# DLRM tower on one core: grams of single samples in four column quarters of TensorE, and another order of the head

### What is the reference?

```python
combined = concatenate([dense[:, None, :], e], axis=1)         # 2048 x 27 x 128; e[:, f] = tbl_f[ids[:, f]]
gram = einsum('bfd,bgd->bfg', combined, combined)
z = concatenate([dense, gram[:, iu, ju]], axis=1)              # iu, ju: upper triangle, 351 pairs
h = concatenate([z, dense], axis=1)                            # 607 columns
h = maximum(h @ W1 + b1, 0); h = maximum(h @ W2 + b2, 0)       # 512, then 256 columns
y = h @ W3                                                     # 2048 x 1
```

### Which lines change?

A gram instruction takes one sample instead of two: 26 columns by 26, every second number of a row of ET, so that the elements are 8 bytes apart. Four samples go to the four quarters of the PSUM partitions. A gram step now takes 64 samples (before 32), and ScalarE alone copies its products out; the mask and VectorE's masked copy are gone. In the head, the loads of ids stand between those of the tables, VectorE builds one-hot matrices and splits tables in another order, the matmuls of the first lookups wait for the rounded part of a table and only then for its remainder, with all instructions of the rounded part of a chunk ahead of those of the remainder (in all lookups), and a lookup now stands ahead of a gram step.

```diff
-    PAIR = 2
-    M = PAIR * (F - 1)
-    LANE = P // 2
-    MT = LANE + M
+    M = F - 1
+    LANE = P // GROUP
+    MT = P - LANE + M
-    G_SIZE = 8
+    G_SIZE = 16
+    HEAD_IDS = {1: 1, 3: 2, 5: 3, 7: 4}
...
-            steps += grams[i:i + 1] + hots[i:i + 1]
+            steps += hots[i:i + 1] + grams[i:i + 1]
...
+            def load_next_oidx(n):
+                if n >= ID_RING:
+                    d, fill = divmod(n - ID_RING, HOT_FILLS)
+                    m = chunk_number(d, FILL_LAST[fill])
+                    sp.wait_ge(hot_full[m % RING], m // RING + 1)
+                load_oidx(n)
...
                 if h == 2:
-                    load_oidx(1)
                     load_dense(0)
-            for n in range(2, ID_RING):
-                load_oidx(n)
+                if h in HEAD_IDS:
+                    load_next_oidx(HEAD_IDS[h])
...
                 if d == 0 and k0 == 0:
-                    pe.wait_ge(lo_ready, t + 1)
+                    pe.wait_ge(hi_ready, t + 1)
                 pe.wait_ge(hot_full[m % RING], m // RING + 1)
-                for i in range(many):
-                    for tab in (tab_hi, tab_lo):
+                for tab in (tab_hi, tab_lo):
+                    if d == 0 and k0 == 0 and tab is tab_lo:
+                        pe.wait_ge(lo_ready, t + 1)
+                    for i in range(many):
...
-                    for q in range(GROUP // PAIR):
-                        two = ET[:, tile % ET_RING, j, q].rearrange("p f s -> p (f s)")
+                    for q in range(GROUP):
                         gram = nc.tensor.matmul(psG[g % 2][q * LANE:q * LANE + M, a * M:(a + 1) * M],
-                                                two[:, 0:M], two[:, PAIR:], start=True, stop=True)
+                                                ET[:, tile % ET_RING, j, q // 2, 0:M, q % 2],
+                                                ET[:, tile % ET_RING, j, q // 2, 1:F, q % 2],
+                                                start=True, stop=True)
...
-            def empty_gram_first(d, i):
+            def empty_gram(d, i):
                 g = gram_number(d, i)
                 act.wait_ge(G_full[g % 2], g // 2 + 1)
-                nc.scalar.copy(gram_rows(d, i), gram_samples(g, 0)).then_inc(G_first[g % 2], 1)
+                nc.scalar.copy(gram_rows(d, i),
+                               psG[g % 2][0:MT, 0:G_SIZE * M].rearrange("p (a f) -> p a f", a=G_SIZE)
+                               ).then_inc(G_out[g % 2], 1)
...
-            def empty_gram(d, i):
-                g = gram_number(d, i)
-                dve.wait_ge(G_first[g % 2], g // 2 + 1)
-                mine = second[0:MT, :].bitcast(i32).unsqueeze(2).to_broadcast([MT, G_SIZE, F - 1])
-                nc.vector.copy_predicated(gram_rows(d, i), mine, gram_samples(g, 1)).then_inc(G_out[g % 2], 1)
...
+            for psum in psG:
+                nc.vector.memset(psum[:, :], 0.0).then_inc(G_cleared, 1)
             dve.wait_ge(row_int_ready, len(K_KINDS))
...
             for m in range(RING):
                 build_one_hot(m)
-            split_table(0)
-            split_table(1)
-            for psum in psG:
-                nc.vector.memset(psum[:, :], 0.0).then_inc(G_cleared, 1)
+                if m % 2:
+                    split_table(m // 2)
...
                     if step[0] == "hot":
+                        m = chunk_number(step[1], step[2]) + RING
+                        if m < DUOS * CHUNKS:
+                            build_one_hot(m)
                         if step[1] == 0 and step[2] % 2 == 0 and built_tables < NS:
                             split_table(built_tables)
                             built_tables += 1
-                        m = chunk_number(step[1], step[2]) + RING
-                        if m < DUOS * CHUNKS:
-                            build_one_hot(m)
```

More of the change, by code:

```diff
@@ L126, in steps_of @@
             first, second = layers(SUPERS - 1, 0)[-3:], layers_of(h)
-            return (grams[:2] + first[:1] + grams[2:] + first[1:2] + second[:2] + first[2:] + second[2:])
+            return (grams[:1] + first[:1] + grams[1:] + first[1:2] + second[:2] + first[2:] + second[2:])
         turns = turns_of(h)
@@ L189, in dlrm_program @@
         E = sb("E", [P, SLOTS, 4, D], f32)
-        ET = sb("ET", [P, ET_RING, TILE_J, 2, F, PAIR], f32)
+        ET = sb("ET", [P, ET_RING, TILE_J, 2, F, 2], f32)
         tab_hi = sb("tab_hi", [P, sum(TABLE_K), D], f32r)
@@ L197, in dlrm_program @@
         ident = sb("ident", [P, P], f32)
-        second = sb("second", [P, 1], f32)
         S = sb("S", [P, P, F - 1], f32)
@@ L247, in dlrm_program @@
         zeroed, ident_ready, row_id_ready = sem("zeroed"), sem("ident_ready"), sem("row_id_ready")
-        row_int_ready, second_ready = sem("row_int_ready"), sem("second_ready")
+        row_int_ready = sem("row_int_ready")
         hi_ready, lo_ready = sem("hi_ready"), sem("lo_ready")
@@ L253, in dlrm_program @@
         bank_full, bank_out = sems("bank_full", BANKS), sems("bank_out", BANKS)
-        G_full, G_first, G_out = sems("G_full", 2), sems("G_first", 2), sems("G_out", 2)
+        G_full, G_out = sems("G_full", 2), sems("G_out", 2)
         G_cleared = sem("G_cleared")
@@ L344, in _ @@
                         n = step[1] * HOT_FILLS + FILL_LAST.index(step[2]) + ID_RING
[L345 to L348, removed]
+                        if max(HEAD_IDS.values()) < n < DUOS * HOT_FILLS:
+                            load_next_oidx(n)
                             if n == HOT_FILLS + 1:
@@ L510, in copy_out @@
             return nc.scalar.copy(sbuf, psum) if eng is nc.scalar else nc.vector.tensor_copy(sbuf, psum)
-        def gram_samples(g, q):
-            return psG[g % 2][0:MT, 0:G_SIZE * M].rearrange("p (a f s) -> p a f s", a=G_SIZE, s=PAIR)[:, :, :, q]
         def gram_rows(d, i):
@@ L525, in empty_columns @@
                 at = block[0] - COLUMNS[b][0]
[L526 to L529, removed]
+                turned = bank[rows, at * P:(at + n) * P].rearrange("p (c s f) -> p s c f", c=n, s=GROUP)
+                copied = copy_out(eng, turned[:, :, :, 0:high],
+                                  U[rows, :, base:base + n * high].rearrange("p s (c f) -> p s c f", c=n))
             copied.then_inc(emptied, 1)
@@ L572, in empty_gathered @@
                         bank[:, i * P:(i + many) * P].rearrange(
-                            "p (f j h s) -> p f j h s", f=many, h=2, s=PAIR))
+                            "p (f j h s) -> p f j h s", f=many, h=2, s=2))
                 copied.then_inc(emptied, 1)
@@ L580, in place_dense @@
                                             dense[:, d % 2, half * P:(half + 1) * P].rearrange(
-                                                "p (j h s) -> p j h s", h=2, s=PAIR))
+                                                "p (j h s) -> p j h s", h=2, s=2))
                 placed.then_inc(dense_out, 1)
@@ L592, in empty_hot @@
                         psB[bank][:, 0:many * DUO].rearrange(
-                            "p (f t j h s) -> p t f j h s", f=many, t=2, h=2, s=PAIR)[:, half])
+                            "p (f t j h s) -> p t f j h s", f=many, t=2, h=2, s=2)[:, half])
                 copied.then_inc(bank_out[bank], 1)
-            def empty_gram_first(d, i):
+            def empty_gram(d, i):
                 g = gram_number(d, i)
                 act.wait_ge(G_full[g % 2], g // 2 + 1)
-                nc.scalar.copy(gram_rows(d, i), gram_samples(g, 0)).then_inc(G_first[g % 2], 1)
+                nc.scalar.copy(gram_rows(d, i),
+                               psG[g % 2][0:MT, 0:G_SIZE * M].rearrange("p (a f) -> p a f", a=G_SIZE)
+                               ).then_inc(G_out[g % 2], 1)
             def round_pairs(u, piece, kp):
@@ L628, in _ @@
                     elif step[0] == "gram":
-                        empty_gram_first(step[1], step[2])
+                        empty_gram(step[1], step[2])
                     elif step[0] == "C" and on_scalar(step[3]):
@@ L700, in _ @@
                             built_tables += 1
-                        m = chunk_number(step[1], step[2]) + RING
-                        if m < DUOS * CHUNKS:
-                            build_one_hot(m)
-                    elif step[0] == "gram":
-                        empty_gram(step[1], step[2])
                     elif step[0] == "C" and not on_scalar(step[3]):
```

### What does the profiler show before the change?

The page is one execution under the profiler, slowest core; times in us unless marked ns, Lnnn a source line. Parts: engine busy times, 40 slices in busy tenths (PEclk is TensorE's granted clock), DMA queues, the critical chain, the costliest instruction groups (busy, mean ns, idle before and its releaser), DMA issues.

```text
span 393.6 us, 9369 instructions
## 1 busy us (share of the span) xinstructions
PE 353.2 (90%) x4074; PEld 312.5 (79%) x4074; DVE 237.4 (60%) x276; ACT 127.1 (32%) x311; POOL 263.6 (67%) x280
## 2 busy tenths in 40 slices
PE   0735899986899999999999999999999999999997
PEld 0735789975798889787997888787997889688777
DVE  3836989985566657565767657476666647313231
ACT  2340434432144314232344323222343223134231
POOL 5785877777777777777777777777777777750000
PEclk9995999999899999999999999999999999999999
DMA  7994493332332323432332323432333323210000
GB/s 175 255 242 131 104 307 85 100 108 59 87 99 78 79 66 97 121 94 68 95 81 79 81 67 97 133 82 68 95 87 84 81 53 83 54 48 3 2 2 0
DMA packets 19843, 36.70 MB, mean 93 GB/s; under 512 B 6389, under 2 KB 9077, under 8 KB 19802
## 3 DMA queue, kind: packets, MB, share of 16 engines
q0 software_dynamic: 8704, 17.84, 18.1%
q1 hardware_dynamic: 11098, 18.26, 16.9%
HBM read 36.07 MB, written 0.01 MB: 92 GB/s over the span
## 4 chain that ended last, share of the span: by engine, by line
PE 73%; POOL 11%; DMA 7%; issue 5%; SPq 2%; DVE 1%; ACT 0%
PE psB L387 28%; PE psG L413 12%; POOL E L296 11%; PE psB L466 9%; PE psB L473 7%; PE psB L373 7%; DMA oidx<-hot_idx 6%; PE psB L459 4%; PE psB L426 4%; PE psB L480 2%; SPq L316 2%; PE psB L442 2%; DMA E<-tbl,gidx 1%; DVE one_hot L649 0%; ACT ET L590 0%
## 5 line engine op out<-in xcount | busy, mean ns | idle before, releaser
L296 POOL DMA_INDIRECT E<-tbl,gidx x272 | 262.8, 966 | 87.4 <-issue 81.4
L649 DVE TENSOR_TENSOR one_hot<-oidx,psR 125x1024 fp32r<-125x1024 int32 (+1 forms) x152 | 176.8, 1189 | 87.3 <-PE psB L387 73.1
L387 PE MATMUL psB<-one_hot,tab_hi 125*128 125x256 f32 x592 | 161.0, 306 | 24.5 <-DVE one_hot L649 12.4
L387 PE MATMUL psB<-one_hot,tab_lo 125*128 125x256 f32 x592 | 150.9, 289 | 0.0
L387 PEld LDWEIGHTS psB<-one_hot,tab_hi 125*128 125x128 f32 x592 | 116.8, 197 | 28.0 <-issue 25.7
L387 PEld LDWEIGHTS psB<-one_hot,tab_lo 125*128 125x128 f32 x592 | 117.1, 198 | 0.7 <-issue 0.5
L413 PE MATMUL psG<-ET 128*52 128x52 f32 x2048 | 62.0, 214 | 6.0 <-issue 4.6
L570 ACT COPY ET<-psB 128x512 f32<-128x512 f32 (+3 forms) x80 | 44.3, 574 | 71.5 <-PE psB L373 71.4
L413 PEld LDWEIGHTS psG<-ET 128*52 128x52 f32 x2048 | 54.5, 128 | 15.2 <-issue 8.7
L373 PE MATMUL psB<-ident,E 128*128 128x128 f32 x272 | 43.0, 281 | 6.4 <-DMA E<-tbl,gidx 6.4
L599 ACT COPY S<-psG 116x208 f32<-116x208 f32 x64 | 21.3, 334 | 69.3 <-PE psG L413 60.8
(11 more groups left out here) (41 smaller groups left out, 156.0 us busy)
## 6 DMA issues: line engine op xcount, KB each, us to landing
oidx<-hot_idx SPq DMA_DIRECT2D x32, 256.0 KB
E<-tbl,gidx POOLq DMA_INDIRECT x272
ET<-tbl SPq DMA_DIRECT2D x3, 448.0 KB
dense<-dense_pairs SPq DMA_DIRECT2D x8, 128.0 KB, 4.4
oidx<-hot_idx SPq DMA_DIRECT2D x8, 128.0 KB
Zd<-dense_rows SPq DMA_DIRECT2D x4, 256.0 KB, 2.7
UH<-tbl SPq DMA_DIRECT2D x2, 448.0 KB
S<-tbl SPq DMA_DIRECT2D x2, 448.0 KB
```

What stands on the lines that cost most here:

```text
L296: nc.gpsimd.indirect_dma_start(E[:, n % SLOTS, i, :], None, gathered[feature_and_tile(n, i)[0]], bass.IndirectOffsetOnAxis(ap=gidx[:, 4 * ...
L387: product = nc.tensor.matmul(bank[:, t % 2 * DUO:(t % 2 + 1) * DUO], tab[0:ROWS_P, TABLE_BASE[t] + k0 + i, :], one_hot[0:ROWS_P, m % RING, ...
L649: nc.vector.tensor_tensor(one_hot[0:ROWS_P, m % RING, 0:many], ids, rows, ALU.is_equal).then_inc(hot_full[m % RING], 1)
```

### How long did it take before?

| | |
|---|---|
| time, median of 3 runs (lowest to highest) | 394.43 us (392.61 to 400.87) |
| profiled execution: its own time, its span | 395.37 us, 393.6 us |
| TensorE matmuls busy | 353.2 us (90%), 4074 |
| GpSimd busy | 263.6 us (67%) |
| VectorE busy | 237.4 us (60%) |
| ScalarE busy | 127.1 us (32%) |
| TensorE in the page's 40 slices, in tenths | 0735899986899999999999999999999999999997 |
| TensorE, gram line: busy | 62.0 us in 2048 instructions |
| VectorE, masked copy of the grams: busy | 25.2 us in 64 |

### What was predicted before the run?

TensorE was taken to bound the kernel after the head, GpSimd's gathers close behind and then setting the pace: 394.4 - 12 - 1.3 - 1 = 380 us, 8 times in 10 between 373 and 397.

### What happened to the run time?

The edit cost 3.5% of the run time.

The change made the kernel slower: 407.82 us (median of 10 runs, 406.01 to 410.12) against 394.23 us before, a ratio of 1.035 with a 95% interval of 1.032 to 1.038. The profiled execution, whose rows are shown here, has a span of 409.7 us (before 393.6 us); with 411.54 us it is one of the longer ones of the change, 3.7 us above the median.

The account below looks back on a forecast made before the run.

Parts of the forecast that it names:

- 26 columns take 35 ns alone and 8.8 ns with four quarters side by side, so 4096 take 36 us, 22 us less: TensorE's grams: if four quarters overlap as two do, the 4096 new instructions take 36 us instead of 58.
- The head is worth up to 9 us: In the head, VectorE idled 9.03 us for the third load of ids; moving it earlier saves up to 9 us.
- The last transposes come 12 us earlier, then the gathers set the pace: 380 us: At the end: last transposes 12 us earlier, gram fills behind save 1.3 us, GpSimd's slot waits 1 us less: 380 us.
- The strongest way to the other side: Rival: 26-column gram instructions still 28.4 ns, so 116 us, 58 more, less 9: 443 us; slower by over 2%: 0.15.

### Why was the prediction wrong?

The main cause is that TensorE runs out of instructions. The change replaces 2048 gram instructions by 4096 that are three times as fast, and they are used up faster than the next ones are fetched. In the change TensorE stands still 17 times, for 0.2 to 2.0 us and 20.5 us in sum, inside the gram steps or right behind them, always at the same place of a block of 256 instructions and until 1.2 to 1.6 us after a packet of 256 has landed; the kernel before has no such stop. That is more than the 13.6 us by which the change is slower. Grams that need 39 us take 74.5 us, 13.2 us more than the 61.3 us of before. Of these 36 us, 18 are such stops, 9 are short pauses at other places inside the steps, and most of the rest are waits right behind a step, for ScalarE's copy of its products or for gathered rows.

Two runs bear it out. Slower instructions cost nothing: with all 4096 of them put on two quarters of the array, each taking 14.4 ns instead of 9.4, the kernel took 407.84 us, as long as the change itself with 407.82, and its stops of this kind fell to 12.1 us. And with two of four samples left out, 2048 instructions of the same form in the same order of steps, no such stop was left and the time was 383.22 us.

*26 columns take 35 ns alone and 8.8 ns with four quarters side by side, so 4096 take 36 us, 22 us less.* The rate was about right: where nothing is missing, 128 take 1.21 us, 9.4 ns each, 39 us in all. Whether the distance of 8 bytes between the elements has a share in the 0.6 ns above the forecast was not tried. The Trainium skill, in "TensorE: Matmul & The Clock Gate", Part 3, has matmuls in separate column groups run side by side; the trace agrees, with 9.4 ns in four quarters and 14.4 ns in two. The step that failed is the one after it: I took that rate as the sum for 4096 of them. A weight load and a matmul every 9.4 ns use 256 instructions in 1.2 us, and by the trace TensorE gets them only every 3.6 to 3.7 us when it has to wait for each packet: 1.1 to 1.3 us until the packet starts, 0.9 to 1.1 us for it (0.9 to 1.4 us over the whole trace), 1.3 to 1.6 us until work goes on. Before, 128 matmuls of grams in a row, where they stand so at the end, took 3.5 us, close to that; elsewhere lookups with 120 ns a matmul lay between each 32 of them, and 256 instructions lasted longer still. The page before had the sign of it, 32 packets in the instruction queue, and I did not ask what they were for.

The Trainium skill, in "Runtime: NRT & Kernel Launch", section "Instruction fetch mechanics", says that instructions come in blocks of 16 KiB, 256 of them, and that fetching is hidden because instructions are issued more slowly than they are fetched. The block size agrees with the packets of this trace. That it stays hidden does not hold here: the stops end 1.2 to 1.6 us behind a packet, and they go when there are half as many gram instructions.

*The head is worth up to 9 us.* It is worth nothing that the runs can tell: put into the kernel before alone, it took 393.6 us against 393.92. The first gram starts 9.6 us earlier, but TensorE then waits for gathered rows until the lead is 2.6 us at 97 us. I had the gathers set the pace only at the end; they set it in the first 100 us as well. The page before showed it: I read TensorE as busy for nine tenths or more from about 70 us on, but its slices from 79 to 108 us have 8, 6 and 8 tenths.

*The last transposes come 12 us earlier, then the gathers set the pace: 380 us.* The gathers would have allowed it: with half of the samples, they started until 348.7 us without a wait for slots, and the kernel took 383.2 us. With the change it went the other way round. The stops hold up the transposes that free the slots, and the gathers wait 13.0 us (before 4.1) and start until 360.8 us.

*The strongest way to the other side, an instruction of 26 columns that still takes 28.4 ns, 443 us.* The side was right and the mechanism wrong. The instruction is fast; the mean of 18.2 ns is 9.4 ns of work and 8.8 ns of stops and waits.

What I left out entirely is the size of the step, the order and the clock. A step of 64 samples, at the new rate, asks for four times as many instructions in a row as a step before. It also puts second transposes of the products right behind first ones, for whose copies they wait, at five places instead of one; and in the new order four first transposes stand right behind a gram step (before none) and wait for its copy. With steps of 32 samples in the old order the new grams took 390.9 us, 3 us less than before: the stops at the packets' place fell from 20.5 to 7.4 us, and the transposes of the products took 14.7 us instead of 19.1. How much of the 17 us between the two kernels is due to the shorter bursts and how much to the order was not separated by a run. The first and second layer took 4.5 us more because of the clock: behind four of the stops, of 1.5 to 2.0 us, it was granted at 0.50 for a stretch, the level of 1.2 GHz, and three groups of their matmuls that fell into such stretches lost 4.7 us.

### What carries over to other kernels?

Splitting TensorE's work into smaller, faster instructions pays only as long as the instructions can be fetched: count them (weight loads too) and compare the time that a burst of 256 takes with what the traces show for a packet, here 3.6 to 3.7 us from one to the next. When TensorE stops with nothing named as the cause, look whether the stop ends at a fixed distance behind a packet of the instruction queue, and whether the stops lie a multiple of 256 instructions apart. Shorter bursts with wide matmuls between them give back part of it. An earlier start of one engine is worth nothing where another one delivers its input at a fixed rate.

### What did the runs show of the hardware?

- The instruction queue moved 16,384-byte packets at 64 bytes for each matmul and weight load of TensorE (48 packets for 12,244 instructions, 32 for 8148), and work stopped by a missing one went on 1.2 to 1.6 us after it landed. Where TensorE had to wait for one packet after another, they came 3.6 to 3.7 us apart.
- Gram instructions of 26 columns, fp32, started every 9.4 ns in four column quarters and every 14.4 to 15.8 ns in two; those of 52 columns in two halves every 28.4 ns.
- Inside the gram steps of the change there are also 44 short pauses of 0.08 to 0.28 us, 9 us in sum, which do not lie at the packets' place; most steps without a long stop took 1.6 to 2.0 us, not 1.21. With the slower instructions in two quarters there were 15, of 0.09 to 0.15 us. What makes them wasn't tried.
